# Out weight split in the last two turns of attention, and two token tiles of the output projection inside the last turn

### Which function is being tuned?

```
q = heads(layernorm(x) @ Wq) * 64**-0.5                    # 16 heads of 64
k, v = heads(context @ Wkv), a null key and value put ahead of each
out = softmax(q k^T) v                                     # 8 x 224 x 1024
out = out @ Wout                                           # 1024 x 512
mu, var = mean(out), var(out)                              # over 512
x = x + tanh(g_xattn[1]) * ((out - mu) * rsqrt(var + 1e-6) * ln_scale + ln_bias)
x = x + tanh(g_ffn[1]) * quantised_ffn(layernorm(x))
```

### What does the change do?

The output projection moves into the block of attention, without a barrier between them. The out weight is fetched at the start of the last group of heads and split in eight steps (W0 to W3 in the turn before the last, W4 to W7 in the last one). The first three tiles of aT are fetched once the last key and value projection is done, which their tokens' attention precedes. Tiles 0 and 1 are split (B0, B1) and projected in four halves of twelve matmuls (P0 to P3) inside the last turn. The remaining tiles follow right behind the last turn's steps; their loop, and those of the norms, are those of the block that is removed. The tiles of the projection get their place in the memory that attention leaves.

```diff
@@ -1008,6 +1008,7 @@
     def __init__(self, m, d):
         self.d = d
+        self.wout, = m.passing(("wout", [P, INNER // P, D], F32))
...
+BEFORE_LAST = ("S0 R0 G0 C4 G1 T00 T01 S1 R1 G2 T02 C5 C6 G3 C7 A0 T10 S2 R2 G4 T11 T12 Q G5 W0 A1 T20 "
+               "S3 R3 G6 T21 T22 W1 G7 W2 A2 T30 G8 T31 T32 W3 G9 A3").split()
+LAST = ("S0 R0 W4 W5 T00 T01 S1 R1 W6 W7 T02 B0 A0 P0 T10 S2 R2 T11 T12 B1 P1 A1 T20 S3 R3 T21 T22 P2 A2 T30 T31 T32 P3 "
+        "A3").split()
+
+
 def turn_steps(project=True, read_on=True, keys=False, values=False):
-    steps = [x for x in TURN if (project or x[0] not in "GCQ") and (read_on or x[0] != "c")]
+    if not read_on:
+        return BEFORE_LAST if project else LAST
+    steps = [x for x in TURN if project or x[0] not in "GCQ"]
...
         m.sb("rest", [P, kv.UNDER - (2 * HG * MP + 2 * 6 * HG * 2 * DH + 2 * 4 * 2 * S + 2 * HG * DH + DH)])
+        o_wh1, o_wl1, o_land, o_scale, o_bias, o_wh0, o_wl0, o_ah, o_al = m.passing(
+            ("o_wh1", [P, KI // 2, D], F32R), ("o_wl1", [P, KI // 2, D], F32R), ("o_land", [P, RA, KI, P], F32),
+            ("o_scale", [P, D], F32), ("o_bias", [P, D], F32),
+            ("o_wh0", [P, KI // 2, D], F32R), ("o_wl0", [P, KI // 2, D], F32R),
+            ("o_ah", [P, RA, KI, P], F32R), ("o_al", [P, RA, KI, P], F32R))
...
                 pair(g, B // 2 - 1, g * B + (B - 2), g * (B // 2) + (B // 2 - 1), change=True)
             g = NG - 1
+            if last_group:
+                last_group()
             with e.Fori(0, B // 2 - 1) as k:
                 pair(g, k, k * 2 + g * B, k + g * (B // 2))
...
+                def load_a(e):
+                    for i in range(4):
+                        sp.wait_ge(ao_out[i], 16 * (NU // 2) + (0 if e < 10 else 16))
+                    sp.dma_start(aland[:, e % RA], d["aT"][:, P * e:P * (e + 1)].rearrange("(k p) t -> p k t", p=P)
+                                 ).then_inc(a_in[e % RA], 16)
+
+                def load_x(e):
+                    sp.dma_start(xt[:, e % RX, :], rows("x2", e)).then_inc(x_in[e % RX], 16)
+
+                def load_out_weights():
+                    sp.wait_ge(w_lo, 2 * NG)
+                    for h in (0, 1):
+                        half = slice(KI // 2 * h, KI // 2 * (h + 1))
+                        sp.dma_start(wland_o[:, half, :], d["wout"].rearrange("(k p) n -> p k n", p=P)[:, half, :]
+                                     ).then_inc(ow_in[h], 16)
+
                 def unit(u, par, turn, here, next1, next2, kind):
                     if kind["project"]:
                         queries(u + 1, *next1)
+                    else:
+                        sp.wait_ge(pj_ready, NU * NJ)
+                        for e in range(RA):
+                            load_a(e)
...
+                        sp.dma_start(bias_b[:, :], d["ln_bias"].partition_broadcast(P)).then_inc(const_in, 16)
                     for j in range(8):
                         if j == 4:
                             store(u, par, *here, 0)
                         if kind["read_on"]:
                             piece(u + 2, next2[1], j)
+                    if not kind["project"]:
+                        sp.wait_ge(sc_ready, NU * 8)
+                        for e in range(RX):
+                            load_x(e)
...
-                run(sp, unit, group_start)
-                for i in range(4):
-                    sp.wait_ge(ao_out[i], 16 * (NU // 2) + 16)
+                run(sp, unit, group_start, load_out_weights)
+                for e in range(RA, NE + RX):
+                    if e < NE:
+                        sp.wait_ge(a_lo, e - RA + 1)
+                        load_a(e)
+                    if e >= RX:
+                        k = e - RX
+                        sp.wait_ge(x_new, k + 1)
+                        sp.dma_start(rows("x3", k), xt[:, k % RX, :]).then_inc(x_out[k % RX], 16)
+                        sp.wait_ge(x_out[k % RX], 16 * (k // RX + 1))
+                        if e < NE:
+                            sp.wait_ge(y_ready, k + 1)
+                            load_x(e)
...
+                def split_rows(e):
+                    act.wait_ge(a_in[e % RA], 16 * (e // RA + 1))
+                    if e >= RA:
+                        act.wait_ge(out_ready, e - RA + 1)
+                    nc.scalar.activation(ah[:, e % RA], aland[:, e % RA], ACT.Copy).then_inc(a_hi, 1)
+
+                def split_out(kt):
+                    act.wait_ge(ow_in[2 * kt // KI], 16)
+                    act.wait_ge(pj_ready, NU * NJ - (5 if kt < KI // 2 else 0))
+                    nc.scalar.activation(out_weight(o_wh, kt), wland_o[:, kt, :], ACT.Copy).then_inc(ow_hi, 1)
+
...
+                        elif step[0] == "W":
+                            split_out(int(step[1]))
+                        elif step[0] == "B":
+                            split_rows(int(step[1]))
...
                 run(act, unit)
+                for e in range(NE + 3):
+                    if e + 2 < NE:
+                        split_rows(e + 2)
+                    if e < NE:
+                        act.wait_ge(rs1_ready, e + 1)
+                        if e >= 2:
+                            act.wait_ge(x_new, e - 1)
+                        nc.scalar.activation(z[:, e % 2, :], psum[0:P, OUT_BANK[e % 4], :], ACT.Identity,
+                                             bias=rs1[:, e % 2, 1:2], scale=rs1[:, e % 2, 0:1]).then_inc(z_ready, 1)
...
                 run(dve, unit)
+                own = Chain(dve, dve_own)
+                own.step(v.memset(ymax[:, :], 0.0))
+                own.wait()
+                dve.wait_ge(const_in, 32)
+                for tile in (scale_b, bias_b):
+                    v.tensor_scalar(tile[:, :], tile[:, :], tg[0:P, 1:2], None, ALU.mult).then_inc(ln_ready, 1)
+                for e in range(NE + 3):
+                    if e < NE:
+                        dve.wait_ge(out_ready, e + 1)
+                        own.step(v.bn_stats(st1[:, e % 2, :], psum[0:P, OUT_BANK[e % 4], :]))
+                        own.wait()
+                        if e >= 2:
+                            dve.wait_ge(rs1_ready, e - 1)
+                        v.bn_aggr(mv1[:, e % 2, :], st1[:, e % 2, :]).then_inc(mv1_ready, 1)
+                        if e + 2 < NE:
+                            split_rows(e + 2)
...
+                def out_project(e, k0, k1):
+
+                    pe.wait_ge(a_lo, e + 1)
+                    for kt in range(k0, k1):
+                        if e == 0:
+                            pe.wait_ge(ow_lo, kt + 1)
+                        ins = three(nc, psum[0:P, OUT_BANK[e % 4], :], ah[:, e % RA, kt, :], al[:, e % RA, kt, :],
+                                    out_weight(o_wh, kt), out_weight(o_wl, kt), kt == 0, kt == KI - 1)
+                    if k1 == KI:
+                        ins.then_inc(out_ready, 1)
+
...
                         if step[0] == "G":
                             project(u, int(step[1]), next1[0])
+                        elif step[0] == "P":
+                            e, half = divmod(int(step[1]), 2)
+                            out_project(e, KI // 2 * half, KI // 2 * (half + 1))
...
                 run(pe, unit)
...
+                    if 2 <= e < NE:
+                        if e == 2:
+                            pe.wait_ge(exp_done, NU * 8 + 2)
                         if e >= 4:
                             pe.wait_ge(z_ready, e - 3)
...
+                        out_project(e, 0, KI)
...
-            phase_attention(nc, psum, ident, kv, d)
-        ymax = m.sb("ymax", [P, NP])
-        (ohi, olo), (y_all,) = m.shared([("ohi", [P, 2, NI1, P], F32R), ("olo", [P, 2, NI1, P], F32R)],
-                                        [("y_all", [P, KD, T], F32)])
-        phase_attention_out(nc, psum, ident, tg, ymax, y_all, d)
+            phase_attention(nc, psum, ident, kv, tg, ymax, y_all, d)
+        m.sb("y_home", [P, KD, T])
```

More of the change, by code:

```diff
@@ L1052, in turn_steps, with phase_attention @@
     return steps
-def phase_attention(nc, psum, ident, kv, d):
+def phase_attention(nc, psum, ident, kv, tg, ymax, y_all, d):
     HG = 4
@@ L1063, in phase_attention @@
     BK = 512
-    NP = 10
+    NJ = 10
     NU = NG * B
+    KI = INNER // P
+    RA, RX = 3, 6
     with Mem(nc, "p4") as m:
         wland, land, w_in, c_in = kv.weights, kv.context, kv.w_in, kv.c_in
+        _, o_xt, o_z, o_y, o_small = m.passing(("o_skip", [P, 64], F32), ("o_xt", [P, RX, D], F32), ("o_z", [P, 2, D], F32),
+                                      ("o_y", [P, 2, D], F32), ("o_small", [P, 41], F32))
         kt_ = m.sb("kt", [P, 2, HG, MP], F32R)
@@ L1086, in phase_attention, with rows, out_weight @@
         s = m.sem
+        st1, st2 = (o_small[:, 12 * i:12 * i + 12].rearrange("p (a n) -> p a n", a=2) for i in range(2))
+        mv1, mv2, rs1, rs2 = (o_small[:, 24 + 4 * i:28 + 4 * i].rearrange("p (a n) -> p a n", a=2) for i in range(4))
+        nhalf = o_small[:, 40:41]
```

(143 more changed lines are left out.)

171 lines of the change are left out of this document (removed).

### What does the profiler show before the change?

How to read it: one execution, slowest core, us unless ns; L and a number is a source line. 1 busy time by engine, 2 the same in 40 slices (tenths; PEclk the granted TensorE clock), 3 DMA queues, 4 the chain that set the end, 5 groups by cost and what they waited for, 6 DMA issues and landing times. The chain is left out here.

```text
span 2706.4 us, 46044 instructions
## 1 busy us (share of the span) xinstructions
PE 2545.0 (94%) x16219; PEld 2374.3 (88%) x16219; DVE 1796.2 (66%) x2963; ACT 1355.0 (50%) x2358; POOL 460.2 (17%) x741
## 2 busy tenths in 40 slices
PE   5899999989999999999999999999999777998589
PEld 4688889989999999999999999999999765997567
DVE  9777775347666777677766666776766555339864
ACT  5421112345555555555655555655555435347764
POOL 3110100001111111111111111111111156016000
PEclk8899999999999999999999999999999888999889
DMA  6522232452222232222232222222222062012553
GB/s 197 183 70 87 81 102 101 140 165 74 80 72 78 83 111 68 83 73 75 76 106 81 72 78 81 80 74 78 73 80 64 6 184 86 27 38 91 227 151 112
DMA packets 199926, 256.51 MB, mean 95 GB/s; under 512 B 12139, under 2 KB 165739, under 8 KB 199780
## 3 DMA queue, kind: packets, MB, share of 16 engines
q1 hardware_dynamic: 191588, 247.25, 30.3%
q10 hardware_dynamic: 8192, 7.35, 0.8%
HBM read 204.74 MB, written 49.81 MB: 94 GB/s over the span
## 5 line engine op out<-in xcount | busy, mean ns | idle before, releaser
L1255 ACT ACTIVATE p_p<-psum,p_negm 112x751 f32<-112x751 f32 x256 | 225.0, 884 | 313.3 <-DVE p_negm L1324 313.3
L1305 DVE TENSOR_TENSOR p_kt<-psum,p_kt 64x376 fp32r<-64x376 f32 (+1 forms) x256 | 140.1, 547 | 209.5 <-ACT p_kt L1238 207.7
L1199 POOL TENSOR_TENSOR p_hold<-p_rinv 112x1 f32<-112x1 f32 x256 | 49.9, 195 | 1330.6 <-DVE p_rinv L1331 1330.5
L1336 DVE TENSOR_TENSOR p_pt<-psum,p_pt 125x448 fp32r<-125x448 f32 (+1 forms) x384 | 226.9, 618 | 12.9 <-ACT p_pt L1263 9.3
L1200 POOL TENSOR_SCALAR p_p<-p_p,p_rinv 112x751 f32<-112x751 f32 x256 | 234.1, 914 | 0.0
L1324 DVE TENSOR_REDUCE p_negm<-psum 112x1 f32<-112x751 f32 x256 | 227.5, 928 | 9.3 <-issue 4.6
L133 PE MATMUL psum<-kv_wh,p_ch 128*125 128x256 f32 x768 | 223.9, 291 | 0.9 <-DVE p_kt L1305 0.9
L133 PE MATMUL psum<-kv_wh,kv_ch 128*125 128x256 f32 x768 | 218.3, 284 | 1.2 <-DVE p_kt L1305 1.2
L135 PE MATMUL psum<-kv_wh,p_cl 128*125 128x256 f32 x768 | 216.1, 281 | 0.0
L134 PE MATMUL psum<-kv_wl,p_ch 128*125 128x256 f32 x768 | 216.0, 281 | 0.0
L135 PE MATMUL psum<-kv_wh,kv_cl 128*125 128x256 f32 x768 | 215.1, 280 | 0.0
(11 more groups left out here) (294 smaller groups left out, 7497.1 us busy)
## 6 DMA issues: line engine op xcount, KB each, us to landing
kv_land<-in_ctx_t SPq DMA_DIRECT2D x256, 376.0 KB, 3.3
p_q<-scratch_qT SPq DMA_DIRECT2D x64, 224.0 KB
p_sq<-in_w_q SPq DMA_DIRECT2D x24, 384.0 KB, 3.6
scratch_wdq<-p_st SPq DMA_DIRECT2D x24, 384.0 KB, 2.6
scratch_upT<-all_y_all SPq DMA_DIRECT2D x10, 896.0 KB, 4.8
kv_wland<-in_wkv SPq DMA_DIRECT2D x8, 1024.0 KB, 8.7
p_ctxn<-in_ctx SPq DMA_DIRECT2D x8, 896.0 KB, 8.3
kv_x<-scratch_x SPq DMA_DIRECT2D x14, 512.0 KB, 3.8
```

The costliest lines, as they stand in the source:

```text
L1255: nc.scalar.activation(p[:, n % 4, 0:MK], psum[0:TT, 2 * i:2 * i + 2, :].rearrange("p a n -> p (a n)")[:, 0:MK], ACT.Exp, bias=negm[:, n % ...
L1305: ins = v.tensor_tensor(kt_[DH:P, 1 - par, 2 * j + e, t0:t1], bank[DH * e:DH * (e + 1), 0:t1 - t0], f(kt_[0:DH, 1 - par, 2 * j + e, t0:t1] ...
L1336: v.tensor_tensor(half_of_p(rows, h, c, 1), turned(rows, c), f(half_of_p(rows, h, c, 0)), ALU.subtract).then_inc(at_done, 1)
```

### What were the times without the change?

| what | value |
|---|---|
| time, median of 3 | 2704.45 us (2703.76 to 2705.07) |
| profiled execution | 2708.21 us, span 2706.4 us |
| TensorE busy | 2545.0 us, 94% |
| VectorE busy | 1796.2 us, 66% |
| ScalarE busy | 1355.0 us, 50% |
| GpSimd busy | 460.2 us, 17% |
| mean granted TensorE clock | 0.969 |

### Faster or slower?

The kernel now needs 0.58% less time.

| | before | after |
|---|---|---|
| time, median | 2704.76 us (4 runs, 2703.76 to 2706.21) | 2690.90 us (4 runs, 2686.22 to 2694.43) |
| ratio after to before | | 0.9942, 95% interval 0.9930 to 0.9953 |
| profiled execution, span | 2706.4 us | 2691.8 us |
| mean granted TensorE clock | 0.969 | 0.974 |

What follows compares the result with a forecast made beforehand. The prediction took the limit to be TensorE's 28.8 us gap between the last attention product and projection tile 2. Its terms, 24 - 5 - 2 = 17 us less, gave 2687.5 us, range 2679 to 2697.

Steps and rivals of the forecast that it cites:

- the gap behind the attention: From the last attention product to tile 2 of the projection: 28.8 us before, of which about 24 us go.
- Behind the last attention product about 5 us remain of the 28.8 us up to tile 2, 24 us are gone: Before tile 2 only the product's tail, two constants' scaling, one statistic and tile 2's split remain: 5 us, about 24 saved.
- The last turn gets 5 us longer: In attention's last turn, four pieces of twelve matmuls, partly in waits, and two weight splits give back 5 us.
- The prediction's case against itself: Every piece at the lower clock and exposed (20 us), GpSimd's backlog 8 us: 2709 us; slower by over 0.2%: chance 0.02.
- GpSimd still has 14 tiles to normalise, so 2 us of TensorE's lead are lost: Behind the last turn, GpSimd, 18.4 of 20 us busy, keeps TensorE from holding all its two tiles' lead: 2 us back.
- Nothing more is given back: Across the whole kernel, the sum counts only 5 us and 2 us as given back, with no further loss.

Runs made afterwards that it cites:

- the third split: Changed kernel with tile 2 also split in the last turn, ahead of the last attention product: 2691.92 us, ratio 0.9933 to the kernel before.

### Why was the prediction right, and which of its terms were off?

The main cause of the 13.9 us is that GpSimd's chain over the 14 tiles of the projection starts 16.4 us earlier against the last turn, and has about the same length as before: from its first multiplication of z (the normalised product, times ln_scale) to the feed-forward's first matmul it takes 97.5 us before and 98.4 us after. It starts earlier because the fetch of the out weight and of aT, the barrier and the splits no longer stand between the last attention product and the first statistic. With the bias additions taken off GpSimd (and tile 2 split in the last turn) the distance between tiles fell from 6.17 to 5.93 us, and the stretch from the last turn's first score matmul to the feed-forward's first matmul from 151.7 to 143.9 us. So the chain through GpSimd sets the pace there, by a narrow margin: without the additions TensorE was busy 20.00 of 20 us and had no waits left. That run also made VectorE's splits shorter (1.19 us instead of 1.75), so it does not say whether GpSimd's own work or its meeting with VectorE counts for more.

The prediction's direction and its range of 2679 to 2697 us held; its time of 2687.5 us was 3.4 us too low (2690.9). It rested on the gap behind the attention, with three sizes in it. Point by point:

- *Behind the last attention product about 5 us remain of the 28.8 us up to tile 2, 24 us are gone.* It measured 5.33 us, so 23.5 us: right, with the terms named (the product's own tail, two constants, one statistic, the split of tile 2).
- *The last turn gets 5 us longer.* It got 3.6 us longer, so the term was over-sized. The 48 matmuls took 12.5 us in the turn, the first seven 0.43 us apart and the rest 0.23. From then on TensorE was at its higher clock level (granted clock 0.94, against 0.67 before), and the three attention products behind them took 1.5 us or less instead of 2.6 each. The prediction's case against itself, with every piece at the lower clock and exposed (20 us), did not come.
- *GpSimd still has 14 tiles to normalise, so 2 us of TensorE's lead are lost.* The mechanism is right and the term is too small: tile 2 starts 19.9 us earlier against the turn, the last projection matmul 16.5 us, so 3.3 us are lost. About 2.3 us of TensorE's lead go at once, in eleven matmuls 0.43 us apart behind the wait of 5.33 us, and a wait of 1.78 us for ScalarE's y follows. Taking the first loss away gained nothing: with tile 2 split early, the 5.33 us wait and the slow matmuls behind it were gone, TensorE was 4.5 us ahead, and the stretch from the last turn to the feed-forward was 0.9 us longer, not shorter. TensorE's lead went into waits of 3.2 and 3.5 us.
- *Nothing more is given back.* This step is missing from the sum. Between the last projection matmul and the feed-forward's first matmul 1.1 us are lost: the feed-forward's first load is issued 2.1 us behind the last copy of y (start 2265.00, load 2267.14), against 1.5 us before (2281.23 and 2282.74), and its weights reach ScalarE 0.45 us later. Every variant of the changed kernel shows a loss of this kind: 23.5 to 23.9 us between the two matmuls, where the kernel before has 22.8. What makes them slower was not tried. A further 0.9 us between the spans lies outside the stage.

The sum as measured is 23.5 - 3.6 - 3.3 - 1.1 = 15.5 us in the stretch, and 13.9 us in the medians.

One thing the prediction didn't ask is which part of the change carries the gain; it counted the tiles inside the turn as part of a single gap. With the two tiles projected behind the turn instead, and all else kept, the stretch from the last turn to the feed-forward was 151.8 us against 150.8 us and the time 2690.7 us against 2690.9. The two tiles inside the turn, the visible half of the change, are worth about 1 us: without them TensorE has those 48 matmuls to fill the wait for tile 2's split, tile 0 starts 0.2 us behind the last product, and the statistics wait for it only 1.3 us longer. With the early fetch and no barrier alone, and every split and projection matmul behind the turn, the stretch was 158.4 us against 166.2 us before: these two are worth 7.8 us, and the early splits 6.6 us (158.4 to 151.8).

What stays open is the size of the gain from starting GpSimd earlier still: with the constants and tile 0's statistic moved into the turn the chain started 3.9 us earlier and the stretch fell by 2.7 us, as the third multiplication of z came only 2.6 us earlier. That GpSimd waited there for ScalarE and VectorE (1.81 and 0.69 us) is read from the trace; what would remove these waits was not tried. How the 7.8 us of fetch and barrier divide between the two was not tried either. Each stretch is that of one profiled execution. The total times place the kernel with late splits (2697.5 us) behind the others, but they can't tell the variants with the tile, the third split or the statistic moved from the changed kernel, as their intervals overlap.

### What carries over to other kernels?

When two phases are joined, read from the trace which engine is without a wait in the steady part of the second phase, and count the gain by when that engine's chain starts. Look also whether its instructions last longer beside another engine's, as GpSimd's do here beside VectorE's split. The start of the busiest-looking engine (here TensorE, 19.9 of 20 us busy) can move by 4.5 us and bring nothing. Fetch and split operands before the seam first: that gave 14.4 of 15.5 us here. Work moved into the waits of the earlier phase brought only 1.0 us here, as it could have filled the wait behind the seam as well.

### What did the runs show of the hardware?

GpSimd and VectorE hold each other up. The instruction with which GpSimd starts the moments of a norm, on one element of each partition, takes 0.19 us while VectorE runs no instruction with two tensors of SBUF as inputs, and 1.04 us when VectorE is at its split of 128x1024, which has two. The rows of VectorE in the changed kernel's steady part, then GpSimd's beside them:

```profile
2211.61 0.18 DVE L1556 BATCH_NORM_AGGREGATE p_o_small<-p_o_small 128x2 f32<-128x6 f32 x1
2211.78 1.75 DVE L1436 TENSOR_TENSOR p_o_al<-p_o_land,p_o_ah 128x1024 fp32r<-128x1024 f32 x1
2213.45 0.67 DVE L1562 TENSOR_REDUCE all_ymax<-p_o_y 128x1 f32<-128x512 f32 x1
...
2212.53 1.04 POOL L1290 TENSOR_SCALAR p_o_small<-p_o_small 128x1 f32<-128x1 f32 x1
...
2214.94 0.19 POOL L1290 TENSOR_SCALAR p_o_small<-p_o_small 128x1 f32<-128x1 f32 x1
```

The split ends at 2213.53 and GpSimd's instruction at 2213.57. That is no accident: in the eight profiled executions this instruction took 0.51 us or more 95 times in the stage, and each time it ended 0.04 to 0.06 us behind an instruction of VectorE with two inputs in SBUF. So it is held until that instruction is over, and not slowed by a factor.

The other way round, it is GpSimd's addition of the bias (128x512, two inputs in SBUF) that lengthens the split. The split takes 1.23 us in the kernel before while GpSimd was idle, 1.75 us in the changed kernel, where it starts beside the addition, and 1.19 us with the bias additions left out, although GpSimd's small instruction still lasts 1.07 us beside it. The row of the kernel before, then those of the kernel without the additions:

```profile
2181.76 1.23 DVE L1605 TENSOR_TENSOR p_al<-p_aland,p_ah 128x1024 fp32r<-128x1024 f32 x1
...
2214.35 1.19 DVE L1436 TENSOR_TENSOR p_o_al<-p_o_land,p_o_ah 128x1024 fp32r<-128x1024 f32 x1
...
2214.52 1.07 POOL L1290 TENSOR_SCALAR p_o_small<-p_o_small 128x1 f32<-128x1 f32 x1 [1.05 <-DVE p_o_small L1556]
```

The Trainium skill, GPSIMD Engine Reference, Specifications, says that GpSimd's SBUF interfaces are shared with VectorE, with contention when a VectorE instruction has two SBUF inputs; the trace agrees, with 1.04 us against 0.19 us. Some 0.85 us of each tile's 6.17 us on GpSimd are such a delay. Without it GpSimd would need some 5.3 us, less than the 5.93 us a tile at which TensorE was the limit once the bias additions were left out; so I estimate that at most 0.24 us a tile could be won back. That was not tried.

TensorE fell to its lower level (1.2 GHz) behind the wait of 5.33 us in the changed kernel, with a granted clock of 0.75 from 2170 to 2180, and with tile 2 split early the granted clock averaged 0.83 in each of the two 10 us stretches around waits of 3.2 and 3.5 us.

The stages ahead of the last turn, the same in all kernels but for the weight's fetch and first splits, ended up to 7.8 us apart from one profiled execution to another, which is over half of the gain that was measured.
